# Fourth attention: maximum and bias of the exponential in one VectorE instruction

**Profile.** One profiled execution on the slowest core, in us unless ns is written; L12 is line 12 of the kernel. 1 busy time (PEld: TensorE's weight loads), 2 busy tenths in 40 slices (PEclk: granted clock), 3 DMA queues, 4 the chain that ended last, 5 costly groups with the idle time before them and its releaser, 6 DMA issues. The chain is left out here.

```text
span 1071.6 us, 15390 instructions
## 1 busy us (share of the span) xinstructions
PE 925.5 (86%) x5416; PEld 537.4 (50%) x5416; DVE 618.7 (58%) x1290; ACT 527.6 (49%) x797; POOL 257.3 (24%) x304
## 2 busy tenths in 40 slices
PE   5799988997998548799889768878887999999996
PEld 3344436665587334434346623433445655666663
DVE  4688836445245874735457599999996411211213
ACT  3277773212433665568754159989985212222210
POOL 4011100000000001314532237667773050000022
PEclk9599998998999869989989875565558799999998
DMA  3513301000496004657252447789773021111012
GB/s 120 163 42 83 109 18 45 0 1 25 119 68 70 0 1 126 173 170 130 42 221 40 91 110 157 148 135 223 148 151 67 1 98 35 50 41 44 25 46 87
DMA packets 130794, 91.63 MB, mean 86 GB/s; under 512 B 92890, under 2 KB 119812, under 8 KB 129012
## 3 DMA queue, kind: packets, MB, share of 16 engines
q1 hardware_dynamic: 125822, 83.42, 34.8%
q0 software_dynamic: 1536, 4.20, 1.2%
q10 hardware_dynamic: 3360, 3.04, 0.8%
HBM read 55.50 MB, written 15.86 MB: 67 GB/s over the span
## 5 line engine op out<-in xcount | busy, mean ns | idle before, releaser
L2374 ACT ACTIVATE sb_l_E<-PS,sb_l_NB,sb_L3SQS 128x1024 uint8<-128x1024 f32 x128 | 154.4, 1207 | 18.8 <-DVE sb_l_NB L2423 9.3
L2420 DVE TENSOR_REDUCE sb_l_NM<-PS 128x1 f32<-128x1024 f32 x128 | 155.5, 1214 | 1.9 <-PE PS L2321 1.9
L2321 PE MATMUL PS<-sb_l_K,sb_l_Q 128*128 128x512 bf16 x256 | 125.5, 593 | 31.7 <-ACT sb_l_E L2374 22.0
L2265 POOL CAST sb_l_ET<-sb_l_EP 128x1024 bf16<-128x1024 uint8 x127 | 127.9, 1044 | 58.1 <-DMA sb_l_EP<-sb_l_E 58.1
L630 DVE TENSOR_REDUCE sb_negmax<-PS 128x2 f32<-128x512 f32 x128 | 84.1, 689 | 17.6 <-PE PS L470 17.4
L2331 PEld LDWEIGHTS PS<-sb_L3VI,sb_l_ET 128*128 128x128 bf16 x1024 | 54.4, 112 | 67.7 <-issue 47.1
L1385 PE MATMUL PS<-sb_L3w,sb_block_xT 128*128 x184 | 82.8, 593 | 0.7 <-issue 0.7
L618 ACT ACTIVATE sb_E<-PS 128x1024 f32<-128x1024 f32 x64 | 65.5, 1023 | 29.7 <-PE PS L533 29.6
L940 ACT ACTIVATE sb_E<-PS 128x1024 f32<-128x1024 f32 x64 | 65.3, 1024 | 26.4 <-PE PS L847 22.7
L863 POOL MEMSET sb_rms_eps<- 128x1 f32 x1 | 0.1, 98 | 275.0 <-POOLq L181 275.0
L1497 DVE TENSOR_TENSOR sb_hidden<-sb_hidden,PS 128x512 f32<-128x512 f32 x23 | 15.8, 688 | 84.6 <-ACT sb_hidden L1458 84.6
(11 more groups left out here) (356 smaller groups left out, 1773.7 us busy)
## 6 DMA issues: line engine op xcount, KB each, us to landing
sb_Q<-q SPq DMA_DIRECT2D x45, 192.0 KB
sb_L3w<-L3w SPq DMA_DIRECT2D x16, 512.0 KB, 5.8
sb_K<-k SPq DMA_DIRECT2D x24, 192.0 KB
sb_W2E<-L3w SPq DMA_DIRECT2D x8, 512.0 KB, 4.5
q<-sb_q_parts SPq DMA_DIRECT2D x12, 256.0 KB, 8.3
xs<-zero_row SPq DMA_DIRECT2D x1, 2944.0 KB, 47.3
sb_block_x<-xs SPq DMA_DIRECT2D x23, 128.0 KB, 2.2
ys<-sb_block_y ACTq DMA_DIRECT2D x23, 128.0 KB, 2.4
```

Source lines behind the costliest of these rows:

```text
L2265: return eng.tensor_copy(ET[:, u % CRING], EP[:, u // 2 % TRING, :, :, u % 2])
L2321: ins = pe.matmul(core.bank(2 * (n % SRING) + half), Q[:, h % RING, t * P:(t + 1) * P], K[:, h % RING, half * HALF:(half + 1) * HALF], sta ...
L2374: act.activation(E[:, n // 2 % ERING, :, n % 2], S(n), ACT.Exp, bias=NB[:, n:n + 1], scale=scale_of(h, t), accum_out=ZS[:, n:n + 1]).then_ ...
L2420: dve.tensor_reduce(NM[:, n:n + 1], S(n), axis=AX.X, op=ALU.max, negate=True).then_inc(maxed, 1)
```

**Timings so far.**

| What | Value |
|---|---|
| median time | 1071.74 us |
| profiled execution, span | 1071.6 us |
| 628 to 814 us (the loop), VectorE, ScalarE, TensorE, GpSimd busy | 178.34, 167.20, 151.28, 129.53 us |
| same stretch: granted TensorE clock, DMA share | 0.56, 0.75 |
| VectorE idle before its 128 maxima | 1.9 us |
| per head on VectorE: reciprocal L2432, multiplication L2434 | 194 ns, 291 ns |
| score matmuls L2321, one of 128x512 | 593 ns |
| 128x1024 addition on VectorE, PSUM and a broadcast operand, into SBUF (L2400) | 1221 ns |

**Reference program.**

```python
q = fq_sym((x @ Wq + bq) * scale)          # 8-bit steps, one scale for each token and head
k, v = fq_sym(k, axis=-1), fq_sym(v, axis=2)
attn = softmax(einsum('bhqd,bhkd->bhqk', q, k))
attn = fq_unsigned(attn)                   # round(attn / max * 255) for each row
out = einsum('bhqk,bhkd->bhqd', attn, v) @ Wp + bp
```

**Modification.** One instruction now reads the 128x1024 scores, adds a per-row offset (-ln 255 divided by the scale), multiplies by the negated scale, and takes the minimum over the row: this is the bias itself. Its elementwise result (128x1024, float32) goes to the two halves of the idle buffer `XT` in turn. The offsets (in `IQ`'s place) and negated scales are made once before the loop. The reciprocals of the row sums now use two small buffers in turn instead of one per unit.

```diff
+                dve.wait_ge(q_halved, 2)
+                dve.wait_ge(q_ratio, 2)
+                dve.tensor_scalar(NSQ[:, :], SQS, -1.0, None, ALU.mult).then_inc(factored, 1)
+                dve.tensor_scalar(OFF[:, :], OFF[:, :], -LN255 * HD ** 0.5, None, ALU.mult).then_inc(factored, 1)
+                dve.wait_ge(factored, 2)
                 for n in range(NU + LAG + 1):
                     if n < NU:
+                        h, t = units[n]
                         dve.wait_ge(scored, n + 1)
-                        dve.tensor_reduce(NM[:, n:n + 1], S(n), axis=AX.X, op=ALU.max, negate=True).then_inc(maxed, 1)
-                        h, t = units[n]
-                        dve.wait_ge(maxed, n + 1)
-                        dve.tensor_scalar(NB[:, n:n + 1], NM[:, n:n + 1], scale_of(h, t), LN255,
-                                          ALU.mult, ALU.add).then_inc(biased, 1)
+                        if n >= 2:
+                            dve.wait_ge(biased, n - 1)
+                        dve.tensor_tensor_reduce(SPENT[:, n % 2, :], S(n), of_unit(OFF, h, t).to_broadcast([P, TOK]),
+                                                 of_unit(NSQ, h, t), 3.0e38, ALU.add, ALU.min, NB[:, n:n + 1]
+                                                 ).then_inc(biased, 1)
```

More of the change, by code:

```diff
@@ L2177, in attention_l3 @@
     OUT_FIRST, LN_BANKS = 4, ((6, 7), (4, 5))
-    cleared, scored, maxed, biased, exped, cast_p, cast_v, mixed, inverted, normed = (core.sem(n) for n in (
-        "cleared", "scored", "maxed", "biased", "exped", "cast_p", "cast_v", "mixed", "inverted", "normed"))
+    q_halved, factored = (core.sem(n) for n in ("q_halved", "factored"))
+    cleared, scored, biased, exped, cast_p, cast_v, mixed, inverted, normed = (core.sem(n) for n in (
+        "cleared", "scored", "biased", "exped", "cast_p", "cast_v", "mixed", "inverted", "normed"))
     with ExitStack() as ctx:
@@ L2189, in attention_l3 @@
         ET = core.sb(ctx, "l3_ET", [P, CRING, KB, P], BF16)
-        NM = core.sb(ctx, "l3_NM", [P, NU], F32)
         NB = core.sb(ctx, "l3_NB", [P, NU], F32)
+        NSQ = core.sb(ctx, "l3_nsq", [P, NT * HEADS], F32)
+        OFF = IQ
+        SPENT = core.XT
         ZS = core.sb(ctx, "l3_ZS", [P, NU], F32)
-        RZ = core.sb(ctx, "l3_RZ", [P, NU], F32)
+        RZ = core.sb(ctx, "l3_RZ", [P, 2, NT], F32)
         BB = core.sb(ctx, "bias_all", [P, D], F32)
@@ L2203, in attention_l3 @@
         of_heads = lambda T, half: T[:, 4 * half * HEADS:(4 * half + 4) * HEADS]
-        scale_of = lambda h, t: SQS[:, t * HEADS + h:t * HEADS + h + 1]
+        of_unit = lambda T, h, t: T[:, t * HEADS + h:t * HEADS + h + 1]
         def wait_cast(eng, u):
@@ L2374, in _ @@
                     act.activation(E[:, n // 2 % ERING, :, n % 2], S(n), ACT.Exp, bias=NB[:, n:n + 1],
-                                   scale=scale_of(h, t), accum_out=ZS[:, n:n + 1]).then_inc(exped, 1)
+                                   scale=of_unit(SQS, h, t), accum_out=ZS[:, n:n + 1]).then_inc(exped, 1)
                 for half in range(2):
@@ L2410, in _ @@
                     dve.wait_ge(q_inverse, half + 1)
-                    dve.tensor_scalar(of_heads(SQS, half), of_heads(SQS, half), HD ** -0.5, None, ALU.mult)
+                    dve.tensor_scalar(of_heads(SQS, half), of_heads(SQS, half), HD ** -0.5, None, ALU.mult
+                                      ).then_inc(q_halved, 1)
                     dve.tensor_tensor(heads(QF, half), heads(QF, half), of_heads(IQ, half).unsqueeze(2).to_broadcast(
@@ L2431, in _ @@
                         dve.wait_ge(mixed, u + 1)
-                        dve.reciprocal(RZ[:, h * NT:(h + 1) * NT], ZS[:, h * NT:(h + 1) * NT]).then_inc(inverted, 1)
+                        if h >= 2:
+                            dve.wait_ge(normed, h - 1)
+                        dve.reciprocal(RZ[:, h % 2, :], ZS[:, h * NT:(h + 1) * NT]).then_inc(inverted, 1)
                         dve.wait_ge(inverted, h + 1)
@@ L2435, in _ @@
                                           core.PS[:, 6 + h % 2, 0:NT * HD].rearrange("p (t d) -> p t d", d=HD),
-                                          RZ[:, h * NT:(h + 1) * NT].unsqueeze(2).to_broadcast([P, NT, HD]),
+                                          RZ[:, h % 2, :].unsqueeze(2).to_broadcast([P, NT, HD]),
                                           ALU.mult).then_inc(normed, 1)
```

**After the run.** The edit saved 0.93% of the run time.

The changed kernel takes 1062.05 us (median of nine runs, 1059.8 to 1066.38) against 1071.48 us before. The ratio is 0.9907, 95% interval 0.9883 to 0.993: 9.4 us faster.

The account below looks back on a forecast made before the run. VectorE bounds the fourth attention's loop: 1.25 + 0.45 / 8 = 1.31 us, with ScalarE and score ring at 1.30, so about 1.32 us per unit. Gain 128 x 0.115 = 15 us, less 2 us: 1058.5 us, range 1051 to 1071.

Parts of the forecast that it names:

- what is removed and that it lies on the pacing engine: Fourth attention's loop: VectorE sets the pace at 1.435 us per unit; the small instruction and its semaphore wait go.
- the pace of the loop: Fourth attention's loop: a unit should take about 1.32 us instead of 1.435 us, gaining 15 us over 128 units.
- the 2 us that it set aside: Taken off the gain for DMA transposes and casts coming closer together and two small instructions ahead of the loop: 2 us.
- The wide pass: VectorE's new instruction: 1222 ns and an 89 ns accumulator read starting 1.1 us in, about 1.25 us per unit.
- The prediction's rival: Fused instruction takes more than one pass: 1.5 us per unit plus division, kernel 1087 us; slower by over 0.3%: chance 0.19.
- ScalarE's own limit: Loop's exponentials: accumulator read ends 1.29 us after an exponential's start, so about 1.30 us per unit, close behind VectorE.
- The ring of three score buffers: Loop's score buffers: two score matmuls of 0.593, 1.25, 1.30 and 0.15 us hand-overs, 3.89 / 3 = 1.30 us per unit.
- the rest of the kernel unchanged: Outside the fourth attention's loop: the rest of the kernel does not change.

**Why the prediction was right, and where its terms were off.**

**Main cause.** The fourth attention's loop has 128 units, each a head and 128 queries. Before, VectorE set its pace with a maximum and a small instruction that made the exponential's bias of it, 1.38 us from one maximum to the next where nothing else comes between (a quiet unit); the fused pass takes 1.205 us from start to start. That shortened the loop from 182.2 to 170.3 us. Putting the small instruction back behind the fused one, with nobody waiting for its result, made a unit 1.45 us, the loop 191.9 us and the kernel 1082.18 us: it is VectorE's occupancy, not the shorter way from score to exponential, that counts.

**Right: what is removed and that it lies on the pacing engine.** The prediction said that VectorE sets the loop's pace and that the small instruction with its wait is part of it. It read this from two things: VectorE idle only 1.9 us before 128 maxima, and a start-to-start distance of 1.38 us in a quiet unit. It forecast 1058.5 us in a range of 1051 to 1071; measured 1062.05 us.

**Right within a little, by luck: the pace of the loop.** It forecast 1.32 us per unit, with VectorE's division of each head's result by the row sums included; measured 170.3 / 127 = 1.34 us. But two errors cancelled there. Without waits a unit with its share of the division takes 159.6 / 127 = 1.26 us, some 7 us less over the loop than 1.32 us makes, and the delays that came on top were 10.7 us and not the 2 us that it set aside. The wide pass was put at 1.25 us after a pass of 1222 ns with an accumulator read of 89 ns; it lasted 1280 and 83 ns, and still came every 1.205 us, since neighbouring passes overlap: in the changed kernel one starts at 715.66 us and lasts 1.28 us, and the next starts at 716.87 us. By the Trainium skill, page "DVE: opcode table, instruction layouts, handler registers and perf-mode slots", section "Datapath and trigger behaviour", an ALU stage that reads its own previous result runs without a bubble; the trace agrees that an addition, a multiplication and a running minimum are one pass, 1280 ns against 1214 ns for the maximum. The prediction's rival, that these take more than one pass and the kernel 1087 us, did not occur.

**Too slow: ScalarE's own limit and that of the score buffers.** The prediction took 1.29 to 1.30 us between exponentials, from the end of the accumulator read. In the changed kernel's trace, 75 of 127 exponentials start 1.20 or 1.21 us after the one before, and the next starts before that read ends (718.19 against 718.09 + 0.19 us). Where the maximum alone was taken and the multiplication put ten units behind the scores, 88 of 127 followed each other by 1.18 to 1.20 us, just under the fused pass's 1.205 us; ScalarE is not where the time went. The ring of three score buffers, put at 1.30 us per unit, was too slow as well: the same ring let 75 of 127 units through at 1.20 or 1.21 us.

**Mis-sized: the 2 us set aside for transposes and casts, and for two small instructions ahead of the loop.** The two small instructions cost nothing: the second ends at 631.71 us, and the first pass waits for its scores until 632.71 us. Against its quiet distances the loop lost 10.7 us, 7.1 us of it in waits for scores that the profile names. TensorE works in a fixed order: a unit's multiplication with the values stands behind the scores of the unit eight later, and the next scores behind that multiplication. So this distance is counted in units, and the way of the bytes from the exponential over the DMA transpose and GpSimd's cast is not. From the trace's starts, averaged over the even units 0 to 110: the maximum starts 9.65 us before its unit's cast is done and 11.49 us before the maximum eight units later; with the fused pass 10.21 and 10.75 us. Shorter units took 0.74 us of the slack and later bytes 0.56 us: 1.84 us became 0.54 us, before TensorE has even multiplied. In 11 of the 56 even units the cast was done only after the wide pass eight units later had begun, before in 1. The floats that the fused pass writes are not needed for late bytes: with the maximum alone, which writes none, the 9.65 us had become 10.44 us. One unit (number 50, counted in the trace) in the changed kernel's timeline shows the way:

```profile
699.56 1.28 DVE L2432 CUSTOM_DVE_ANT_0 sb_XT<-PS,sb_l_iq,sb_l_nsq 128x1024 f32<-128x1024 f32 x1
...
705.33 2.80 SPq L2253 DMA_TRANSPOSE sb_l_EP<-sb_l_E  x2
...
708.51 3.01 POOL L2268 CAST sb_l_ET<-sb_l_EP 128x1024 bf16<-128x1024 uint8 x3 [0.59 <-DMA sb_l_EP<-sb_l_E]
...
709.61 0.42 PEld L2334 LDWEIGHTS PS<-sb_L3VI,sb_l_ET 128*128 128x128 bf16 x8 [0.16 <-POOL sb_l_ET L2268]
...
710.71 1.28 DVE L2432 CUSTOM_DVE_ANT_0 sb_XT<-PS,sb_l_iq,sb_l_nsq 128x1024 f32<-128x1024 f32 x1
```

The pass starts at 699.56, the transpose is issued at 705.33, the cast starts at 708.51 and TensorE waits for it until 709.61; the pass of unit 58 starts at 710.71 us. With the multiplication ten units behind the scores instead of eight the loop fell to 163.0 us, VectorE's waits for scores from 8.1 to 1.5 us, and the kernel to 1053.89 us: that shows the mechanism. With the loads of the last layer's weights moved behind the loop, in one run, the loop fell to 166.2 us, and the cast was done 9.52 us after the start of its unit's pass, so these loads make part of the bytes late. The longest wait stayed; there, loads of queries stood ahead of the first transpose.

**Not seen ahead: how far the stages before the loop vary.** The prediction had the rest of the kernel unchanged. In the profiles the loop starts anywhere from 628.0 to 636.4 us, with stages ahead of it whose code is the same but for the two small instructions. The two latest starts, 636.3 and 636.4 us, were in executions of 1068.18 and 1089.1 us, 7 us above the medians of their kernels (1060.76 and 1082.18 us). A difference of a few microseconds between two profiles says nothing of the change, unless it lies in the loop.

**Left open.** With the maximum alone, a constant 0 in place of the bias, the kernel took 1054.41 us, 6.4 us less than the changed kernel in a repeated measurement (1060.76 us), and its loop was 2.5 to 4.1 us shorter. In the profiles its loop also started 3.4 to 7.0 us earlier; why was not found. What the fused pass's extra 75 ns would bring with the longer distance is open too: the maximum alone with ten units took 1052.04 us and 162.8 us in the loop, as good as the fused pass with ten, but one wait for a transpose put 5.43 us between two of its maxima.

**What to carry to other kernels.**

Read the start-to-start distance of the pacing engine's instructions: if it is constant and its idle time is near nothing, an instruction removed there is worth what the distance becomes without it, and not its own duration: the small instruction lasts 214 ns, but with its wait it held 250 ns of the pace (1.38 us with it, 1.13 us for the maximum alone), of which the longer fused pass took 75 ns back. Then look for what counts in units instead of time, such as a fixed distance between a producer and its consumer: 8 x 1.38 = 11.0 us had room for the 9.65 us that transpose and cast needed, 8 x 1.205 = 9.6 us had none for 10.21 us, and a distance of two units more gave 7.3 us back. Judge such a change by the stage's own span in each profile, since other stages can vary by as much as the change brings.

**What the runs showed of the hardware that I had not expected.**

TensorE's granted clock moved with VectorE's pace. In the same stretch of time (columns: length, busy us of PE, PEld, DVE, ACT, POOL, then granted clock, DMA share, GB/s), the kernel before:

```profile
628.00:790.00 162.00, 131.22 (x1074) 60.12 (x1072) 156.92 (x251) 145.44 (x225) 112.69 (x115) 0.56 0.76 155
```

the changed kernel:

```profile
628.00:790.00 162.00, 117.04 (x1110) 52.79 (x1131) 153.04 (x269) 146.33 (x236) 116.35 (x119) 0.74 0.77 162
```

and the one with the small instruction put back:

```profile
628.00:790.00 162.00, 119.40 (x974) 57.68 (x994) 155.69 (x337) 134.20 (x207) 101.84 (x105) 0.54 0.72 145
```

0.56 and 0.54 are mixes near the lower level of 1.2 GHz, 0.74 one further toward 2.4 GHz. With the lower clock TensorE had less to do in the same time: 974 and 1074 matmul records in the stretch at 0.54 and 0.56, 1110 at 0.74. The number of matmuls alone does not order the runs, though: a repeat of the changed kernel had 1105 at 0.66. The mean score matmul went from 593 to 515 ns. No run set the clock by itself, so this is a thing seen with the change, not a tested cause; and it was not what the gain needed, for before VectorE waited only 1.9 us for scores.
